# Two projection banks and two score buffers in the last head pair, its transposes queued ahead of bulk loads

### What does this kernel compute?

```python
def attn(x):                          # x = layernorm(tokens)
    x = rmsnorm(x, norm_w)
    q = x @ Wq; k, v = split(x @ Wkv)
    sim = causal(einsum('bhid,bhjd->bhij', q, k) * SCALE)
    out = sigmoid(x @ Wg) * (softmax(sim) @ v)      # gate per head
    return out @ Wout

def ffn(x):
    return (silu(x @ wg.T) * (x @ wu.T)) @ wd.T     # weights * 1/127

x = x + layernorm(attn(layernorm(x)))
x = x + layernorm(ffn(layernorm(x)))
```

### Which lines change?

Three things change in the last pair. The output projection's units alternate between banks 7 and 5, and a unit waits for the copy of the unit two before it, not of the one before. Bank 5 belonged to the third score buffer, so from the ninth score tile of the last pair on the score tiles rotate over two buffers, not three. SyncE issues the transpose of the last pair's first slot ahead of the first two row loads, and that of the second slot ahead of the first four FFN weight loads.

```diff
--- before.py
+++ after.py
@@ -78,6 +78,25 @@
 X2_BY_BATCH = {28: 0, 29: 1, 30: 2, 35: 3}
 STATS2_BY_BATCH = {16 + k: k for k in range(4)}
 NWO_ATT = 28
+
+
+THREE_BUFFERS = (NG - 1) * TILES_PER_GROUP + 8
+
+
+def score_bank(tile):
+    return 2 * (tile % 3) if tile < THREE_BUFFERS else 2 * (tile % 2)
+
+
+def tiles_before_reuse(tile):
+
+    for k in range(tile - 1, -1, -1):
+        if score_bank(k) == score_bank(tile):
+            return k + 1
+    return 0
+
+
+def wo_bank(unit):
+    return 5 if unit % 2 else 7
 
 
 def last_pair_batch(n):
@@ -350,17 +369,19 @@
                 sp.dma_start(out=gu[:, n % 4].rearrange("p two d c -> p two (d c)"),
                              in_=gub[n % HC]).then_inc(gu_ld[n % 4], 16)
 
-            sp.wait_ge(w_cv, len(WUNITS))
-            sp.wait_ge(proj_ok, NPIECE * NG)
-            load_row(0)
-            load_row(1)
             nf = len(_ffn)
-            sp.wait_ge(w_st[0], 16 * (nf // 2))
-            sp.wait_ge(w_st[1], 16 * (nf // 2))
-            for n in range(4):
-                load_gu(n)
             for j in range(NSB):
                 slot_to_cols(NSB * (NG - 1) + j)
+                if j == 0:
+                    sp.wait_ge(w_cv, len(WUNITS))
+                    sp.wait_ge(proj_ok, NPIECE * NG)
+                    load_row(0)
+                    load_row(1)
+                elif j == 1:
+                    sp.wait_ge(w_st[0], 16 * (nf // 2))
+                    sp.wait_ge(w_st[1], 16 * (nf // 2))
+                    for n in range(4):
+                        load_gu(n)
                 for i in ROWS_BY_SLOT[j]:
                     sp.wait_ge(x1_ok, i - 1)
                     load_row(i)
@@ -581,12 +602,12 @@
                         kb = 2 * i + kk
                         for h in range(2):
                             pr = slice(64 * h, 64 * h + 64)
-                            m = t.matmul(ps[:, 2 * (tile % 3) + h, kk * nq:kk * nq + nq],
+                            m = t.matmul(ps[:, score_bank(tile) + h, kk * nq:kk * nq + nq],
                                          kt[pr, g % 2, kb * 128:(kb + 1) * 128],
                                          qt[pr, g % 2, q0:q0 + nq], start=True, stop=True,
                                          tile_position=(64 * h, 0))
                             if tile >= 3 and kk == 0 and h == 0:
-                                m._wait_ge(exp_ok, tile - 2)
+                                m._wait_ge(exp_ok, tiles_before_reuse(tile))
                     m.then_inc(qk_ok, 1)
 
             def weighted(b):
@@ -648,13 +669,15 @@
                     if part == 0:
                         if unit == 0:
                             t.wait_ge(w_cv, WINDEX[("wo", DC - 1)] + 1)
-                        else:
-                            t.wait_ge(wo_ev, unit)
+                        elif unit >= 2:
+                            t.wait_ge(wo_ev, unit - 1)
+                        if unit == 1:
+                            t.wait_ge(exp_ok, THREE_BUFFERS)
                         if h == 0 and i % 2 == 0:
                             wait_slot(t, NSB * (NG - 1) + i // 2)
                         if unit == 24:
                             t.wait_ge(x2_ok, 3)
-                    out_project(i, h, part, 7)
+                    out_project(i, h, part, wo_bank(unit))
                 if nb in X2_BY_BATCH:
                     i = X2_BY_BATCH[nb]
                     if i == 0:
@@ -767,7 +790,7 @@
                 j, i = SLOT_TILES[tile % TILES_PER_GROUP]
                 if tile >= 6:
                     a.wait_ge(pv_ok, tile - 5)
-                src = ps[:, 2 * (tile % 3):2 * (tile % 3) + 2, :]
+                src = ps[:, score_bank(tile):score_bank(tile) + 2, :]
                 dst = pt[:, tile % 6, :].rearrange("p (h q) -> p h q", h=2)
                 if i == 2 * j + 1:
                     src, dst = src[:, :, 0:256], dst[:, :, 0:256]
@@ -943,7 +966,7 @@
                 nb = last_pair_batch(b)
                 for i, h, part in WO_BY_BATCH.get(nb, ()):
                     if part == 1:
-                        chain = keep_projected(i, h, 7, chain)
+                        chain = keep_projected(i, h, wo_bank(2 * i + h), chain)
                 if nb in STATS2_BY_BATCH:
                     chain = second_stats(STATS2_BY_BATCH[nb], chain)
                 if nb in X2_BY_BATCH:
```

### What did one profiled run look like?

How to read it: one execution, slowest core, us unless ns; L and a number is a source line. 1 busy time by engine, 2 the same in 40 slices (tenths; PEclk the granted TensorE clock), 3 DMA queues, 4 the chain that set the end, 5 groups by cost and what they waited for, 6 DMA issues and landing times.

```text
span 1298.3 us, 31193 instructions; the slowest of 8 cores (1274.1 to 1298.3 us)
## 1 busy us (share of the span) xinstructions
PE 1222.6 (94%) x12544; PEld 720.5 (55%) x12544; DVE 465.5 (36%) x933; ACT 668.8 (52%) x764; POOL 258.6 (20%) x320
## 2 busy tenths in 40 slices
PE   2889999999999999999969898999999999999997
PEld 1664585776857667685745453444444444444443
DVE  5864224343333423333325655622211221122222
ACT  4665777888888888888856550111111111112111
POOL 2022212213121311320006487600000100010001
PEclk9777889999999999999979998999999999999999
DMA  8763443544445453541031225941344044314401
GB/s 265 216 205 108 152 151 97 188 132 155 152 133 176 140 183 121 175 153 28 9 104 38 72 83 153 319 147 49 130 146 146 36 145 160 114 49 162 149 31 65
DMA packets 70813, 170.03 MB, mean 131 GB/s; under 512 B 24208, under 2 KB 24464, under 8 KB 70672
## 3 DMA queue, kind: packets, MB, share of 16 engines
q1 hardware_dynamic: 70672, 168.04, 40.3%
HBM read 136.55 MB, written 27.26 MB: 126 GB/s over the span
## 4 chain that ended last, share of the span: by engine, by line
PE 86%; DVE 5%; POOL 3%; DMA 2%; issue 2%; SPq 1%; ACT 1%; DVEq 0%; POOLq 0%; ACTq 0%
PE ps L709 25%; PE ps L540 14%; PE ps L731 12%; PE ps L584 10%; PE ps L615 10%; PE ps L530 9%; PE ps L625 3%; DVE bst_sb L816 1%; POOL x L457 1%; DMA xt<-x 1%; DMA oall<-on 1%; PE ps L694 1%; PE ps L510 1%; DVE bsr L911 1%; PE ps L635 0%
## 5 line engine op out<-in xcount | busy, mean ns | idle before, releaser
L774 ACT ACTIVATE pt<-ps 128x1024 bf16<-128x1024 f32 x576 | 529.2, 974 | 132.8 <-PE ps L584 123.7
L709 PE MATMUL ps<-x2t,gu 128*128 128x512 bf16 x1536 | 334.4, 379 | 0.4 <-DVE x2t L931 0.4
L709 PEld LDWEIGHTS ps<-x2t,gu 128*128 128x128 bf16 x1536 | 149.5, 98 | 178.9 <-issue 0.5
L793 ACT ACTIVATE sil<-ps 128x512 bf16<-128x512 f32 x96 | 57.3, 597 | 301.1 <-PE ps L709 301.1
L540 PE MATMUL ps<-xatt,wsl 128*128 128x512 bf16 x768 | 204.9, 399 | 4.9 <-DVE kt L839 3.9
L615 PEld LDWEIGHTS ps<-vg,pt 128*128 128x128 bf16 x4352 | 170.4, 98 | 62.8 <-issue 35.2
L615 PE MATMUL ps<-vg,pt 128*128 128x65 bf16 x4352 | 186.9, 195 | 10.5 <-DVE on L903 8.1
L584 PE MATMUL ps<-qt,kt 64*128 64x256 bf16 (+1 forms) x2304 | 173.9, 271 | 2.5 <-ACT gates_sb L762 1.9
L731 PE MATMUL ps<-wd,hT 128*128 128x512 bf16 x720 | 156.1, 379 | 0.0
L987 DVE TENSOR_TENSOR hT<-sil,ps 128x512 bf16<-128x512 bf16 x96 | 66.0, 687 | 250.1 <-ACT sil L793 250.1
L530 PE MATMUL ps<-wsl,xatt 128*128 128x128 bf16 x2048 | 138.8, 224 | 0.3 <-DVE vg L845 0.2
(11 more groups left out here) (56 smaller groups left out, 626.6 us busy)
## 6 DMA issues: line engine op xcount, KB each, us to landing
gu<-gub SPq DMA_DIRECT2D x96, 512.0 KB, 3.5
xt<-x SPq DMA_DIRECT2D x32, 512.0 KB, 6.8
stage<-wqkv SPq DMA_DIRECT2D x24, 512.0 KB, 5.0
stage<-wgate SPq DMA_DIRECT2D x24, 512.0 KB, 6.2
stage<-wup SPq DMA_DIRECT2D x24, 512.0 KB, 6.5
gub<-wbf SPq DMA_DIRECT2D x48, 256.0 KB, 5.8
stage<-wdown SPq DMA_DIRECT2D x24, 512.0 KB, 5.9
rowbuf<-x SPq DMA_DIRECT2D x16, 512.0 KB, 4.2
```

The costliest lines, as they stand in the source:

```text
L709: m = t.matmul(ps[:, 2 * (n % 2) + w, :], gu[:, n % 4, w, dc, :], x2t[:, c, dc, :], start=(dc == 0), stop=(dc == DC - 1))
L774: a.activation(out=dst, in_=src, func=AF.Exp, scale=0.125)._wait_ge(qk_ok, tile + 1).then_inc(exp_ok, 1)
L793: a.activation(out=sil[:, n % 2, :], in_=ps[:, 2 * (n % 2), :], func=AF.Silu, scale=DEQ).then_inc(silu_ok, 1)
```

### What were the times without the change?

| what | before |
|---|---|
| time, median of three | 1285.22 us |
| lowest of three | 1282.79 us |
| span of the profiled execution, slowest core (core 4) | 1298.3 us |
| spans of the other cores | 1274.1 to 1288.3 us |
| TensorE matmul busy | 1222.6 us (94%) |
| ScalarE busy | 668.8 us (52%) |
| VectorE busy | 465.5 us (36%) |
| GpSimd busy | 258.6 us (20%) |

### Did it help?

Faster: a run takes 0.88% less time than it did.

| | before | after |
|---|---|---|
| time, median | 1284.01 us (4 runs) | 1272.67 us (4 runs) |
| span of the profiled execution, slowest core | 1298.3 us (core 4) | 1269.4 us (core 3) |
| spans of the other cores | 1274.1 to 1288.3 us | 1261.8 to 1268.0 us |

The ratio of the times is 0.9912, with a 95% interval of 0.9895 to 0.9928: faster by 0.9%, about 11 us. Some executions, of the kernel before and of one experiment, ran with half the cores at a lower clock and took longer (here one of the four before, at 1470.23 us): the medians count them, the ratios leave them out.

What follows compares the result with a forecast made beforehand. The prediction took TensorE, held up by a transfer, as the bound where the change acts. Its terms, 9.4 + 1.7 + 4 = 15 us, took 1285 to 1270 us, with a range of 1261 to 1280 us.

Steps and rivals of the forecast that it cites:

- First term: Ahead of the first output projection matmul: TensorE's 9.36 us idle for the late-issued transpose goes, counted as 9.4 us.
- Second term: First eight projection matmuls: that idle also costs clock, 3.56 us against 1.83 us for a later eight; gain 1.7 us.
- Third term: First projection to last-pair row loads: TensorE's 4.2 us idle, mostly waits for the previous unit's copy; all 4 us counted.
- The score buffers: Score batches during projections: two buffers cost little, as 2.9 us of TensorE per batch stands against two exponentials of 0.93 us.
- The strongest objection: Last pair's score matmuls: one 0.93 us exponential exposed in each of 32 batches loses 30 us, giving 1300 us.
- The last slot's transpose: TensorE's 4.05 us wait at 780 us, behind GpSimd's residual rows: moves earlier, stays about as long; nothing counted.

### Why was the prediction right, and where its terms were off?

**The main cause.** The gain comes mostly from the first transpose of the last pair, which no longer queues behind the FFN weight loads. With the order of the transfers alone, and one bank and three score buffers as before, the kernel took 1276.30 us against 1284.99 us (ratio 0.9931, 0.9918 to 0.9944). With the weight loads alone moved it took 1276.13 us. With the banks alone it took 1281.58 us (0.9977, 0.9967 to 0.9987). The whole change has a ratio of 0.9912, close to the product of the two parts, 0.9908. The prediction named this cause first, and its 1270 us lie 2.7 us below the 1272.67 us measured; but its terms made 15 us, and about 11 came: each of the three was too large.

**First term, the wait for the transpose: 9.4 us forecast, 6.5 us in the stage.** The mechanism was right; the size was read from one core. In the trace before, the wait was 5.58 to 9.59 us on the eight cores, 7.3 us in the mean, and the profiled core 4 has 9.36. The stretch from the last v projection to the first projection unit fell from 16.3 to 9.8 us in the mean. With the order alone it fell to 9.2 us, by about the mean wait, so the new banks and buffers give back some 0.6 us of it. The Trainium skill says in "DMA: Bandwidth & Descriptors", Queues, rings and completion order, that on each DMA engine descriptors are consumed in ring order; this case's traces agree: in that stretch on core 3 two transposes behind the loads took 9.3 and 7.9 us from issue to landing, and one ahead of them took 2.3 us. The issue itself came 2.8 us late there, behind that of the loads.

**Second term, the clock: 1.7 us forecast, about half of it came.** The prediction laid the slow first eight matmuls (3.56 us, later 1.83) to the wait alone. Without the wait they took 2.71 us on core 3 in the chain after, and the timeline shows 1.90 us on cores 0 and 7 and 2.96 to 3.05 us on cores 1, 5 and 6; over the cores with all eight recorded the mean fell from 3.53 to 2.60 us. With the weight loads alone moved, four cores still took 3.57 us, behind waits of only 0.5 to 2.3 us. On core 3 the granted clock was 0.56 from 648.7 to 655.3 us, near 1.2 GHz, with hardly any idle in it; in the 6 us before, a stretch with no projection between the score tiles, matmuls ran 3.58 us. So the clock falls already in that thin stretch. The step that failed is the assumption that the wait was its only cause. The Trainium skill's "TensorE: Matmul & The Clock Gate", Part 1, has the low level as the default that activity releases; the trace agrees in that the clock was 1.00 again from 655.3 us on, behind denser work.

**Third term, the second bank: 4 us forecast, 2 to 4 measured.** The forecast let a projection unit start while the one before it is copied out, and counted all idle time there. With the banks alone the stage from the first unit to the FFN fell by 2.0 us in the mean and the time by about 3 us (0.23%). Beside the new order the second bank is worth 3.6 us: the kernel with the new order and two score buffers but one bank has a ratio of 0.9940, though its interval, 0.9927 to 0.9953, touches that of the whole change, 0.9895 to 0.9928. The term took nearly all of TensorE's idle for waits on copies; only 2.9 us were, on core 4, where it was read, as on core 3. Those went, but other waits came: with the banks alone, in the mean over the cores, those for the normalized slot grew from 2.0 to 3.3 us and those for exponentials from 0.3 to 0.9 us. In the whole change the chain of core 3 has VectorE's copies and row statistics just ahead of the normalization that TensorE waits for. So the wait partly moved to VectorE's queue.

**The score buffers: no cost counted, none clear of the noise.** The strongest objection was one exposed exponential of 0.93 us in each of 32 batches, 1300 us in all. On core 3 of the kernel after, TensorE waited for exponentials three times, 1.2 us in the whole stage. With the new order and two score buffers, and still one bank, the kernel took 1276.58 us, a ratio of 0.9940 against 0.9931 for the order alone: about 1.2 us more, with intervals that overlap, so a cost of that size is neither shown nor excluded. The forecast that a batch's 2.9 us of TensorE covers its two exponentials held.

**The last slot's transpose: expected to move and to keep its 4.05 us.** That step missed, and the sum did not use it. Before, the wait was on core 4 alone, at most 1.2 us on the others: there the FFN's gate and up matmuls took 475.6 us from the first to the last (773.1 to 1248.7), on core 3 470.9 us (759.8 to 1230.7). After the change the longest wait for any transpose on any core between 600 and 800 us is 1.2 us. The change need not be what removed it: with the new order alone core 7 waited 4.0 us for its last transpose, and with the new order, two score buffers and one bank core 7 waited 3.6 us, while with the banks alone and with the weight loads alone moved no core waited over 1.6 us for it. What brings this wait to one core of an execution is not shown.

What stays open: the stages account for 9.5 of the about 11 us as means over cores, while the time is that of the slowest core; which core that is changes between executions, and the wait for the last transpose, on one core in some of them, adds to it there.

### What carries over to other kernels?

A small transfer that the next matmul needs belongs ahead of the bulk loads on the same issuing engine, even where the loads are needed soon: moving four 512 KB loads behind two transposes gained 0.64%, and nothing showed the loads to be late. Read a wait on all cores before it goes into a sum: here it ranged from 5.58 to 9.59 us in one execution. When a second buffer frees one engine, look at what its partner has queued next, since part of the wait moves there.

### What did the runs show of the hardware that was not expected?

The granted clock fell to 0.56 on core 3 without a long idle: after 6 us in which matmuls ran 3.58 us, with single idles of up to 1.65 us, the next 6.6 us ran near 1.2 GHz. The same stretch of the kernel before, on the same core, was granted 1.00 from 643.4 to 651.9 us; there it fell only in the 9.59 us wait, to 0.65 from 651.9 to 661.4 us and 0.51 from 661.4 to 665.0 us. So the same thin stretch was granted either level.
